# Softmax weights by one-tensor VectorE forms, and a reordered load and store queue, in a fused cross-attention kernel

**Trace summary.** One profiled execution on the slowest core, in us unless ns is written; L12 is line 12 of the kernel. 1 busy time (PEld: TensorE's weight loads), 2 busy tenths in 40 slices (PEclk: granted clock), 3 DMA queues, 4 the chain that ended last, 5 costly groups with the idle time before them and its releaser, 6 DMA issues.

```text
span 1561.2 us, 20134 instructions
## 1 busy us (share of the span) xinstructions
PE 1503.3 (96%) x6528; PEld 1227.8 (79%) x6528; DVE 1205.2 (77%) x1567; ACT 654.7 (42%) x1009; POOL 308.1 (20%) x263
## 2 busy tenths in 40 slices
PE   7999999999999999999998998899999999999997
PEld 6888888888888777788777886688778878888886
DVE  6565768777777878886687767886687999988987
ACT  4333242222222366335644366335644444444443
POOL 0000000000000663208322274106422001110011
PEclk9999999999999999999999999999999999999998
DMA  9999436333334467862887367863779444555553
GB/s 187 222 238 215 127 97 166 111 111 107 107 107 121 103 201 220 196 153 92 230 219 165 100 180 203 198 156 100 216 206 218 128 163 189 190 195 198 198 200 122
DMA packets 231181, 259.80 MB, mean 166 GB/s; under 512 B 34769, under 2 KB 178129, under 8 KB 230865
## 3 DMA queue, kind: packets, MB, share of 16 engines
q1 hardware_dynamic: 231120, 259.06, 59.4%
HBM read 170.92 MB, written 85.98 MB: 165 GB/s over the span
## 4 chain that ended last, share of the span: by engine, by line
PE 34%; DVE 11%; POOL 7%; DMA 6%; issue 4%; ACT 2%; SPq 2%; DVEq 0%; ACTq 0%; POOLq 0%
PE banks L2120 19%; PE banks L1947 12%; PE banks L2040 3%; POOL region_l L802 3%; DMA prob_scratch<-prob 2%; DVE region_l L392 2%; DMA region_f<-q_scratch 2%; DMA am_scratch<-am_out 1%; DVE half_max L1559 1%; DVE region_t L392 1%; DVE region_n L392 1%; DVE banks L1613 1%; DMA region_f<-prob_scratch 1%; POOL region_f L791 1%; DVE region_f L1523 1%
## 5 line engine op out<-in xcount | busy, mean ns | idle before, releaser
L1947 PE MATMUL banks<-region_t,region_n 128*128 128x512 f32 x960 | 219.7, 391 | 8.6 <-DVE region_n L392 7.3
L1947 PEld LDWEIGHTS banks<-region_t,region_n 128*128 128x128 f32 x960 | 181.1, 189 | 46.8 <-DVE region_t L392 9.0
L782 POOL TENSOR_TENSOR region_f<-region_f 128x1024 f32<-128x1024 f32 x23 | 60.1, 2622 | 735.4 <-DVE region_f L1523 630.1
L392 DVE TENSOR_TENSOR region_t<-region_f,region_t 128x1024 fp32r<-128x1024 f32 (+2 forms) x87 | 141.2, 1639 | 69.5 <-ACT region_t L882 57.3
L1947 PE MATMUL banks<-region_t,region_l 128*128 128x512 f32 x768 | 180.2, 396 | 7.3 <-DVE region_l L392 7.2
L1947 PE MATMUL banks<-region_n,region_l 128*128 128x512 f32 x768 | 177.1, 392 | 4.0 <-DVE region_l L392 3.9
L1947 PEld LDWEIGHTS banks<-region_t,region_l 128*128 128x128 f32 x768 | 146.9, 192 | 39.9 <-DVE region_l L392 9.0
L1947 PEld LDWEIGHTS banks<-region_n,region_l 128*128 128x128 f32 x768 | 145.0, 189 | 35.4 <-DVE region_l L392 5.2
L1994 PE MATMUL banks<-region_t,region_l 128*128 128x512 f32 x576 | 135.8, 389 | 0.0
L2040 PE MATMUL banks<-region_t,region_l 128*128 128x512 f32 x480 | 118.0, 394 | 11.6 <-DVE banks L1585 4.3
L1081 ACT CAST region_l<-banks 128x512 fp32r<-128x512 f32 x128 | 73.7, 586 | 124.3 <-DVE banks L1613 90.1
(11 more groups left out here) (129 smaller groups left out, 2412.1 us busy)
## 6 DMA issues: line engine op xcount, KB each, us to landing
region_f<-in_ctx SPq DMA_DIRECT2D x128, 256.0 KB, 5.4
region_f<-prob_scratch SPq DMA_DIRECT2D x160, 128.0 KB, 5.0
region_f<-in_x SPq DMA_DIRECT2D x64, 256.0 KB, 5.7
region_f<-in_x SPq DMA_DIRECT2D x128, 128.0 KB, 2.7
prob_scratch<-prob SPq DMA_DIRECT2D x32, 512.0 KB, 5.1
prob_scratch<-region_f SPq DMA_DIRECT2D x32, 512.0 KB, 3.3
region_f<-in_x SPq DMA_DIRECT2D x16, 1024.0 KB, 4.9
out<-region_f SPq DMA_DIRECT2D x31, 512.0 KB, 2.6
```

The lines of the kernel that those rows point to most:

```text
L392: return nc.vector.tensor_tensor(dst, src, hi.bitcast(F32), ALU.subtract)
L782: nc.gpsimd.tensor_tensor(dst, a, b, ALU.subtract).then_inc(mt_sum, 1)
L1947: mm = nc.tensor.matmul(dst, lhs(a), rhs(b), start=first and n == 0, stop=last and n == len(PASSES) - 1)
```

**Old kernel.**

| | before |
|---|---|
| median time | 1566.95 us |
| profiled execution, its own time | 1563.07 us |
| its span | 1561.2 us |
| TensorE matmul busy | 1503.3 us (96%) |
| VectorE / ScalarE / GpSimd busy | 1205.2 / 654.7 / 308.1 us |
| mean granted TensorE clock | 0.992 |
| store of exponentials, trigger to landing, median | 5.1 us |
| load of context (256 KB), trigger to landing, median | 5.4 us |

**Reference program.**

```python
# x: (4, 1024, 1024)   memory: (4, 2048, 512)   float32 throughout
memory_proj = einsum('bme,de->bmd', memory, W_mem)
scores = einsum('bnd,bmd->bnm', x, memory_proj) / sqrt(1024)
attn = softmax(scores, axis=-1)
memory_context = einsum('bnm,bmd->bnd', attn, memory_proj)
gate = sigmoid(einsum('bnf,df->bnd', concatenate([x, memory_context], -1), W_gate) + b_gate)
fused = x + gate * memory_context
out = fused * rsqrt(mean(fused**2, -1) + 1e-6) * norm_w
```

**Patch.**

- The maximum of a half is kept only as its scaled negative. For the second half one tensor_scalar with a column operand replaces a two-tensor maximum and a multiplication.
- The weight of the first half is one exponential on ScalarE, one unit at a time, right behind the second half's exponentials, in place of a two-tensor subtraction on VectorE and an exponential later. The sum of the halves and its product with the inverse are tensor_scalar instructions, one for each unit, in place of two-tensor instructions over two units.
- On SyncE the loads of memory in natural order (load_mn) stand behind more of the stores of exponentials; one load of raw memory stands behind a load of queries; the load of the last query set stands ahead of the fourth memory load.
- The four memory subtractions of a batch run as two halves each: for groups 1 and 2 in two places, for groups 0 and 3 back to back.
- On ScalarE the first half of a unit is weighted behind the next unit's casts of groups 1 and 2.
- On VectorE the group 1 subtraction and group 2 transpose of the first unit move behind the last score addition. On GpSimd the fourth weight sum stands behind two more query sets (from the second batch on), and in the first batch the first weight sum goes to VectorE. Two casts on ScalarE move by one place (those lines and the declarations are left out below).

```diff
             load_raw(1, 0)
-            sp.wait_ge(mt_ready, 6)
-            load_raw(1, 1)
             for i in range(3):
                 sp.wait_ge(zx_stored[i], 16 * NPAIR)
             load_q(2)
+            sp.wait_ge(mt_ready, 6)
+            load_raw(1, 1)

...
                     load_mn(b, 1)
-                else:
-                    sp.wait_ge(mt_ready, NPROD * (H + 1) + 3)
-                    sp.wait_ge(mt_sum, 4 * (H + 2))
-                    load_mn(b, 0)
                 store_p(b, 0, 2, 0)
                 sp.wait_ge(uq_ready, 3 * (L + 4))
                 load_q(L + 4)
+                store_p(b, 0, 2, 1)
+                sp.wait_ge(mt_ready, NPROD * (H + 1) + 3)
+                sp.wait_ge(mt_sum, 4 * (H + 2))
+                load_mn(b, 0)
+                store_p(b, 0, 3, 0)
                 if b > 0:
                     load_mn(b, 1)
-                store_p(b, 0, 2, 1)
-                if b == 0:
-                    sp.wait_ge(mt_ready, NPROD * (H + 1) + 3)
-                    sp.wait_ge(mt_sum, 4 * (H + 2))
-                    load_mn(b, 0)
-                store_p(b, 0, 3, 0)
-
+
+                store_p(b, 0, 3, 1)
                 sp.wait_ge(mt_ready, NPROD * (H + 1) + 6)
                 load_mn(b, 2)
-                store_p(b, 0, 3, 1)
-                sp.wait_ge(mt_ready, NPROD * (H + 2))
-                load_mn(b, 3)
                 store_p(b, 1, 0, 0)
                 sp.wait_ge(mn_ready, b * MB + 2)
                 load_q(L + 5)
                 store_p(b, 1, 0, 1)
+                sp.wait_ge(mt_ready, NPROD * (H + 2))
+                load_mn(b, 3)
                 store_p(b, 1, 1, 0)
...
                     q_lo(L + 2, 1, 2, 3)
-                    w_sums(H + 1, 4)
                     q_sums(L + 3)
                     q_lo(L + 3, 1, 2, 3)
+                    w_sums(H + 1, 4)
                 for l in (4, 5):
...
                                      accum_out=half_sum[:, UPB * h + unit:UPB * h + unit + 1]).then_inc(exp_done[u], 1)
+                if h:
+
+                    nc.scalar.activation(weight[:, unit:unit + 1], neg_max[:, unit:unit + 1], ACT.Exp,
+                                         bias=neg_max[:, UPB + unit:UPB + unit + 1], scale=-1.0).then_inc(wt_exp, 1)

...

-            def weight_exp(b, i):
-                Q = PPB * b + i // 2
-                act.wait_ge(wt_diff, Q + 1)
-                lo = 2 * (PPB - 1 - i // 2)
-                nc.scalar.activation(weight[:, lo:lo + 2], weight[:, lo:lo + 2], ACT.Exp, scale=SCALE
-                                     ).then_inc(wt_exp, 1)
-
             def first_half(b, i):
                 A = UPB * b + i
                 act.wait_ge(av_done, A * MB + 2)
                 act.wait_ge(wt_step, NWT * (PPB * b + i // 2 + 1))
                 if A > 0:
                     act.wait_ge(am_stored, 64 * A)
-                col = 3 * UPB + am_unit(0, i)
+                col = am_unit(0, i)
                 nc.scalar.activation(am_out[:], am_bank[i % 2][0], ACT.Copy, scale=weight[:, col:col + 1]
...
                     pt_hi_of(b, 1, 0)
-                if i % 2 == 0:
-                    weight_exp(b, i)
                 if i == 0:
                     exps(b, 1, PPB - 1, 1)
                 early()
                 if following and i > 0:
                     pt_hi_of(b, i + 1, 0)
-                first_half(b, i)
                 if following:
                     pt_hi_of(b, i + 1, 1)
                     pt_hi_of(b, i + 1, 2)
+                first_half(b, i)
                 late()
...

-            def mn_lo(b, g):
+            def mn_lo(b, g, *parts):
+
                 dve.wait_ge(mn_hi, b * MB + g + 1)
-                minus_hi(b_mn(b)[:, g, LO].rearrange("p s c -> p (s c)"), b_in[g],
-                         b_mn(b)[:, g, HI].rearrange("p s c -> p (s c)")).then_inc(mn_ready, 1)
+                for part in parts:
+                    ss, cols = slice(2 * part, 2 * part + 2), slice(4 * KW * part, 4 * KW * (part + 1))
+                    op = minus_hi(b_mn(b)[:, g, LO, ss].rearrange("p s c -> p (s c)"), b_in[g][:, cols],
+                                  b_mn(b)[:, g, HI, ss].rearrange("p s c -> p (s c)"))
+                    if part == 1:
+                        op.then_inc(mn_ready, 1)

             def unit_max(b, h, k, u):
                 G, unit = gemm(b, h, k), 2 * pair_of(b, h, k) + u
                 col = UPB * h + unit
-                nc.vector.reduce_max(half_max[:, col:col + 1], bank_pair[2 * (k % 2) + 1 - u][:], AX_X
+                nc.vector.reduce_max(neg_max[:, col:col + 1], bank_pair[2 * (k % 2) + 1 - u][:], AX_X
                                      ).then_inc(max_done[u], 1)
                 dve.wait_ge(max_done[u], G + 1)
-                m = half_max[:, col:col + 1]
+                m = neg_max[:, col:col + 1]
                 if h:
-                    nc.vector.tensor_tensor(run_max[:, unit:unit + 1], m, half_max[:, unit:unit + 1], ALU.max
-                                            ).then_inc(run_done[u], 1)
-                    dve.wait_ge(run_done[u], PPB * b + k + 1)
-                    m = run_max[:, unit:unit + 1]
-                nc.vector.tensor_scalar(neg_max[:, col:col + 1], m, -SCALE, None, ALU.mult).then_inc(neg_ready[u], 1)
+                    nc.vector.tensor_scalar(m, m, -SCALE, neg_max[:, unit:unit + 1], ALU.mult, ALU.min
+                                            ).then_inc(neg_ready[u], 1)
+                else:
+                    nc.vector.tensor_scalar(m, m, -SCALE, None, ALU.mult).then_inc(neg_ready[u], 1)

...

-                Q, lo = PPB * b + i // 2, 2 * (PPB - 1 - i // 2)
-                w, total, inverse, scaled = (weight[:, UPB * n + lo:UPB * n + lo + 2] for n in range(4))
-                nc.vector.tensor_tensor(w, half_max[:, lo:lo + 2], run_max[:, lo:lo + 2], ALU.subtract
-                                        ).then_inc(wt_diff, 1)
-                dve.wait_ge(wt_exp, Q + 1)
+                Q, pair = PPB * b + i // 2, PPB - 1 - i // 2
+                G = gemm_of(b, 1, pair)
+                dve.wait_ge(wt_exp, 2 * (G - PPB * (b + 1) + 1))
                 for u in range(2):
-                    dve.wait_ge(exp_done[u], gemm_of(b, 1, PPB - 1 - i // 2) + 1)
-                nc.vector.tensor_tensor(total, w, half_sum[:, lo:lo + 2], ALU.mult).then_inc(wt_step, 1)
-                dve.wait_ge(wt_step, NWT * Q + 1)
-                nc.vector.tensor_tensor(total, total, half_sum[:, UPB + lo:UPB + lo + 2], ALU.add).then_inc(wt_step, 1)
+                    dve.wait_ge(exp_done[u], G + 1)
+                sums = [half_sum[:, UPB * h + 2 * pair:UPB * h + 2 * pair + 2] for h in range(2)]
+                for u in range(2):
+                    unit = 2 * pair + u
+                    nc.vector.tensor_scalar(half_sum[:, unit:unit + 1], weight[:, unit:unit + 1],
+                                            half_sum[:, unit:unit + 1], half_sum[:, UPB + unit:UPB + unit + 1],
+                                            ALU.mult, ALU.add).then_inc(wt_step, 1)
                 dve.wait_ge(wt_step, NWT * Q + 2)
-                nc.vector.reciprocal(inverse, total).then_inc(wt_step, 1)
+                nc.vector.reciprocal(sums[1], sums[0]).then_inc(wt_step, 1)
                 dve.wait_ge(wt_step, NWT * Q + 3)
-                nc.vector.tensor_tensor(scaled, w, inverse, ALU.mult).then_inc(wt_step, 1)
+                for u in range(2):
+                    unit = 2 * pair + u
+                    nc.vector.tensor_scalar(weight[:, unit:unit + 1], weight[:, unit:unit + 1],
+                                            half_sum[:, UPB + unit:UPB + unit + 1], None, ALU.mult
+                                            ).then_inc(wt_step, 1)

             def join_halves(b, i):
-                A, col = UPB * b + i, 2 * UPB + am_unit(0, i)
+                A, col = UPB * b + i, UPB + am_unit(0, i)
                 dve.wait_ge(av_done, A * MB + MB)
                 dve.wait_ge(first_part, A + 1)
-                nc.vector.scalar_tensor_tensor(out=am_out[:], in0=am_bank[i % 2][1], scalar=weight[:, col:col + 1],
+                nc.vector.scalar_tensor_tensor(out=am_out[:], in0=am_bank[i % 2][1], scalar=half_sum[:, col:col + 1],
                                                in1=am_out[:], op0=ALU.mult, op1=ALU.add).then_inc(am_ready, 1)

             def products_dve(b, i, early=lambda: None, late=lambda: None, following=True):
                 if i == 0:
                     pt_transpose(b, 0, 3)
                     pt_lo_of(b, 0, 2)
-                    mn_lo(b, 3)
+                    mn_lo(b, 3, 0, 1)
                     pt_transpose(b, 1, 0)
...
                     if k == 0 and n == 1:
-                        mn_lo(b, 0)
-                    if k in (1, 2) and n == 1:
-                        mn_lo(b, k)
+                        mn_lo(b, 0, 0, 1)
+                    if k in (1, 2) and n < 2:
+                        mn_lo(b, k, n)
```

(21 more changed lines are left out.)

**Outcome.** The kernel now needs 3.0% less time.

The changed kernel takes 1519.42 us (1518.24 to 1521.15, three runs) against 1566.95 us before: ratio 0.9696, 95% interval 0.9669 to 0.9722, or 47.5 us less. The forecast was 15 us.

The account below looks back on a forecast made before the run. The prediction took TensorE to bound the kernel (busy 1503.3 of 1561.2 us), so only its pauses count. Gains of 10 + 4 + 3 less 2 us make 15 us: 1552 us, 8 times in 10 between 1542 and 1562.

Parts of the forecast that it names:

- Held-up weights cost 10 us: Products stage: one-tensor weights, not held up by GpSimd, give back about 3.3 us in each of three batches, 10 us.
- The move of the first half's weighting lies off TensorE's path: Middle stage: moving this weighting was given no gain, as the products run on TensorE without a pause there.
- Stores ahead of loads, half of 8.8 us: ScalarE's copies into the buffer of exponentials: stores ahead of memory loads halve TensorE's 8.8 us of waits, 4 us less.
- Score additions, 3 us of 8.2: Scores: splitting memory subtractions and moving the first unit's work behind the last addition saves 3 of 8.2 us of waits.
- 2 us of new waits: Middle stage: eight more tiny exponentials a batch on ScalarE and the first unit's later third and fourth groups cost 2 us.
- strongest way to end slower: Late memory loads make ScalarE's cast stall exponentials some 7 us in each of four batches: 1585 us; slower chance 0.06.

**Why the prediction had the direction and missed the size.**

**The main cause.** TensorE stood idle for 28.1 us less (57.9 to 29.8) and took 15.5 us less for the same 6528 matmuls; together that is the 43.6 us by which the profiled span shrank. Of the idle time, 26.6 us are waits of TensorE in the attention stage (37.4 us before, 10.8 after). Of the matmul time some 9 us are the clock, an estimate from the mean granted clocks (0.992 over 1561.2 us, 0.998 over 1517.6 us): pauses were followed by matmuls at half clock, which count as busy. By parts of the stage, the scores of the four batches lost 20.8 us (334.1 to 313.4) and the products with memory 22.5 us (376.1 to 353.6). With all changes of order that act on the scores put into the old kernel and nothing else, it was 21.5 us faster; with the weighting of the first half moved behind ScalarE's casts and nothing else, 18.1 us; with only the weights in one-tensor form, 14.8 us. The last two are cures of one pause, so their gains don't add up.

**Where the forecast fell short.** It gave the products 10 us and the scores 4 + 3 - 2 us; the trace shows 22.5 and 20.8. Three steps failed: a pause was priced at its own length, without the slow matmuls behind it; the move of the first half's weighting was put at nothing; and the scores were reckoned as fractions of two kinds of wait, less than the order of work could reach.

**"Held-up weights cost 10 us": the mechanism was right, the size was off.** The old kernel's small two-tensor instructions took 2.22 and 2.30 us while GpSimd subtracted, in the second of four pairs of units in each of batches one to three, and TensorE then paused 3.35 to 3.38 us there. In the other 13 pairs both took 0.16 us. One-tensor forms took 0.2 us beside the same subtractions, and alone they gave 14.8 us. Three pauses are only 10.1 us. Behind each of them 240 matmuls took 56.18, 56.16 and 57.43 us at a granted clock that stood at half for some microseconds, against 54.74 us for the same 240 at full clock: 5.5 us more in all. The forecast had the waits and not the matmul time behind them, though TensorE's timeline of the kernel before shows 19 matmuls in 7.33 us there (0.39 us each, where 0.227 is usual). The Trainium skill, "SBUF — State Buffer", section "SBUF: two separate sides", says that a VectorE instruction with two inputs in SBUF and a GpSimd instruction that reads SBUF shut each other out for a whole instruction, and not in shares. The trace agrees: a hold of 2.2 to 2.3 us for two columns, beside GpSimd subtractions that average 2.6 us, and none for one-tensor forms.

**"The move of the first half's weighting lies off TensorE's path": wrong.** The forecast put this move at nothing, as the products run without a pause there; alone it gave 18.1 us, more than the forecast of the whole change. But a pause needs two things, a hold and a VectorE that is late already. The old ScalarE waited 5.07 us for the store of the unit before, ahead of that weighting, with the next unit's casts behind it (third batch), and VectorE waited 4.71 us for those casts just ahead of the held-up weights. With the move alone VectorE was held up as long as ever (2.23 and 2.32 us) and TensorE's waits behind it fell from 11.2 to 1.2 us. This also reverses the weight I gave to the forms: with the two-tensor sum and product put back into the changed kernel, it took 1518.73 us, no slower than with the one-tensor forms (1519.42 us). In the finished kernel these two forms are worth nothing measurable; in the old kernel either cure, alone, was worth 15 to 18 us. How much of the move's worth is left once the forms are in was not run.

**"Stores ahead of loads, half of 8.8 us": that half went, and more with it.** The forecast was that TensorE's 8.8 us of waits for ScalarE's copies into the buffer of exponentials would halve. The order of loads and stores alone gave 14.3 us (about 10 to 18), and in its trace the scores lost 10.9 us. Of the 8.8 us it left 5.2, about as forecast. But waits that I had not put down to the queue shrank too: those for score additions from 8.2 to 5.9 us, those for GpSimd in the scores from 6.2 to 4.6 us, and a pause of 2.07 us in the first batch went, behind which six matmuls took 2.89 us where 1.52 is usual. Against that stood 2.5 us of new waits for the copy by which ScalarE seeds a bank.

**"Score additions, 3 us of 8.2": about right alone.** With the memory subtractions split and the first unit's work behind the last score addition, and nothing else, the kernel was 4.6 us faster: the waits for additions fell from 8.2 to 1.7 us, but those for ScalarE's copies rose from 8.8 to 14.0 us. With the order of loads and stores and the small moves on GpSimd and ScalarE beside it, 2.0 and 3.8 us of the two are left. The changes of order in the score stage together gave 21.5 us, where the prediction had 4 + 3. It had put a fraction on 17.0 us of waits, while the waits of score matmuls sum to 26.2 us in the old kernel; the other 9.2 us, and the slow matmuls behind the pause of 2.07 us, had no term.

**"2 us of new waits": near in size, for another reason.** The forecast named more tiny exponentials and two groups that become ready later. It counted eight exponentials a batch; eight take the place of four, at 0.28 us each. What TensorE newly waits for is the copy by which ScalarE seeds a bank: 3.6 us in three batches. Ahead of it a cast of memory waits for its load (2.87 us in the third batch), and the exponentials stand behind that cast; over the span such casts wait 18.1 us for loads, 2.3 us before. This is what the forecast had as its strongest way to end slower, loads that land late and stall the exponentials, but small: 1.1 to 1.3 us in each of three batches and not 7 us in each of four. With the order of loads and stores alone, without the tiny exponentials, 2.5 us of it are there already.

**What stays open.** With the changes of order in the scores alone, the scores lost 17.5 of the 20.8 us. In batches two to four they took the same as in the changed kernel within 0.2 us; the 3.2 us are in the first batch (85.36 us, not 82.25), and what takes them was not run. The one-tensor maxima are one candidate: in the old kernel the two-tensor ones took up to 1.61 us. With the first half's weighting moved and nothing else, the products lost 16.9 of the 22.5 us, and the scores took 2.0 us longer. The remaining 5.6 us of the products are not assigned; the score changes alone took 3.5 us out of the products, but those hang in part on which of their pauses was followed by half clock, so the gains can't simply be added. The one-tensor maxima and the earlier exponential were not run by themselves, nor were GpSimd's moved sums, nor the single moves within the order of loads and stores.

**What to carry to other kernels.**

Where one engine is 96% busy, add up all of its pauses in the stage that a change touches, with the slow matmuls behind them, and ask of each pause which part of the change can reach it. A pause that needs two conditions (an engine that is late, and a hold just then) goes with either of them, so two cures measured alone do not add, and undoing one in the finished kernel may cost nothing. Where two waits stand one behind the other on a path, as with the score additions and the stores, taking one away can lengthen the other (8.2 to 1.7 us, and 8.8 to 14.0 us here), so a small gain alone doesn't mean that the step is worth little. That the two together give more than their sum is not shown: 4.6 and 14.3 us alone, 21.5 us with both and the small moves, which is within the intervals.

**What the runs showed of the hardware that was not expected.**

- Pauses of TensorE of equal length were not equally dear. After a pause of 3.38 us the granted clock stood at half for some microseconds in three batches of the kernel before (240 matmuls in 56.18, 56.16 and 57.43 us), and not at all in one batch of the run with the score changes alone (54.74 us).
- A pause of 2.07 us in the first batch before, with shorter ones of 1.68, 0.69 and 0.69 us in the 20 us ahead of it, was followed by half clock too (0.62 and 0.52 in the two windows of 2 us behind it).
- A tensor_scalar of one column takes 154 ns with constants, 214 ns with one column operand and 264 ns with two (means of the third batch after the change). Two such instructions cost more than one two-tensor instruction that is not held up (160 ns), and a fifth of one that is.
